# Completing h between its rows of four by SP's DMAs instead of VectorE's copies

### Which function is being tuned?

```python
def step(h, _):
    recon = conv2d(h, wt, HEADS)          # 3x3, padding 1
    nu = x / jnp.maximum(recon, EPS)
    h = h * conv2d(nu, wp, HEADS)
    h = h / jnp.maximum(h.sum(axis=1, keepdims=True), EPS)
    return (h, None)
h, _ = lax.scan(step, h, None, length=25)
```

### What was edited?

Before, VectorE copies the odd rows of one half of the partitions to the even rows of the other, in two copies of 64 partitions x 840 elements, right behind the normalisation. After, SP waits for the normalisation of the same pair and issues two DMAs from SBUF to SBUF instead. Each moves 64 partitions x 29 rows of 30 floats (120 bytes a row), over both groups of the pair in one access pattern; to make that pattern regular each group's h has one more row (HN = 30 rows of 30), which stays zero. TensorE's recon waits for a semaphore of its own for each image and pair, which the two DMAs raise by 32. SP's loads of x and stores of h at the ends of the halves now stand in the same loop.

```diff
--- before.py
+++ after.py
@@ -51,7 +51,7 @@
 NB = JB * IB
 ROW = 2 * IB
 NA = JA * ROW
-HN = JB * ROW
+HN = (JB + 1) * ROW
 IMG = 4
 ITERS = 25
 PAIRS = G // 2
@@ -827,10 +827,11 @@
         turned, mb_ready = sem("turned"), sem("mb_ready")
         x_loaded = [sem(f"x_loaded{b}") for b in range(IMG)]
         hs_stored = sem("hs_stored")
-        zeros_set, h_upper, h_ready = sem("zeros_set"), sem("h_upper"), sem("h_ready")
-        recon_full, recon_logged, y_ready, t_ready, nu0_ready, nu_ready, fan_ready = (
-            sem("recon_full"), sem("recon_logged"), sem("y_ready"), sem("t_ready"), sem("nu0_ready"), sem("nu_ready"),
-            sem("fan_ready"))
+        zeros_set, h_upper, h_lower = sem("zeros_set"), sem("h_upper"), sem("h_lower")
+        doubled = [[sem(f"doubled{b}_{k}") for k in range(PAIRS)] for b in range(IMG)]
+        recon_full, recon_logged, y_ready, t_ready, nu0_ready, nu_ready = (
+            sem("recon_full"), sem("recon_logged"), sem("y_ready"), sem("t_ready"), sem("nu0_ready"), sem("nu_ready"))
+        fan_ready = sem("fan_ready")
         update_full, update_used, gs_step = sem("update_full"), sem("update_used"), sem("gs_step")
         sum_full, sum_logged, ys_ready, ts_ready, rs_ready, norm_ready = (
             sem("sum_full"), sem("sum_logged"), sem("ys_ready"), sem("ts_ready"), sem("rs_ready"), sem("norm_ready"))
@@ -840,7 +841,7 @@
 
         def rows(b, g):
 
-            return windows(h[:, b, g, :])[:, :, 1::2, :]
+            return windows(h[:, b, g, :])[:, :, 1:JB:2, :]
 
         def fill_h(engine, b, g, upper):
 
@@ -854,6 +855,11 @@
         def final(m):
 
             return isinstance(m, int) and m // IMG % ITERS == ITERS - 1
+
+        def refills(m, b, k):
+
+            n = m // HALF * IMG + b
+            return b + 1 if n < IMG else IMG + (n - IMG) * PAIRS + k + 1
 
         def turn(f, m, b, d, *k):
 
@@ -888,21 +894,42 @@
                         sp.dma_start(x[q * GC:(q + 1) * GC, b, :, :],
                                      xb_d[image].rearrange("(g c) p n -> p c g n", c=GC)[n]).then_inc(x_loaded[b], 16)
 
-                for b in range(IMG):
-                    load(b, b)
-                for half in range(B // IMG):
-                    for b in range(IMG):
-                        m = (half + 1) * HALF - IMG + b
-                        if m + IMG < TURNS:
-                            sp.wait_ge(nu0_ready, PAIRS * m + PAIRS)
-                            load(b, (half + 1) * IMG + b)
-                    for b in range(IMG):
-                        m = (half + 1) * HALF - IMG + b
+                def reload(m, b):
+                    if final(m) and m + IMG < TURNS:
+                        sp.wait_ge(nu0_ready, PAIRS * m + PAIRS)
+                        load(b, m // HALF * IMG + b + IMG)
+
+                def store(m, b):
+                    if final(m):
                         sp.wait_ge(norm_ready, PAIRS * m + PAIRS)
                         for n, p in enumerate(A_POS):
                             q = a_block(*p)
-                            sp.dma_start(ha_d[half * IMG + b].rearrange("(g c) p n -> p c g n", c=GC)[n],
+                            sp.dma_start(ha_d[m // HALF * IMG + b].rearrange("(g c) p n -> p c g n", c=GC)[n],
                                          hs[q * GC:(q + 1) * GC, :, :]).then_inc(hs_stored, 16)
+
+                def double(m, b, k):
+                    if final(m):
+                        if m + IMG < TURNS:
+                            sp.wait_ge(h_lower, refills(m + IMG, b, k))
+                            sp.sem_inc(doubled[b][k], 32)
+                        return
+                    sp.wait_ge(norm_ready, m * PAIRS + k + 1)
+                    every = h[:, b, pair(k)].rearrange("p g (j w) -> p (g j) w", w=ROW)
+                    every = every[:, 0:2 * JB + 1]
+                    sp.dma_start(every[0:64, 2::2], every[64:128, 1::2][:, 0:JB]).then_inc(doubled[b][k], 16)
+                    sp.dma_start(every[64:128, 0:2 * JB:2], every[0:64, 1::2][:, 0:JB]).then_inc(doubled[b][k], 16)
+
+                def step(m, b, k):
+                    turn(double, m, b, -2, k)
+                    if k == PAIRS - 1:
+                        turn(store, m, b, -2)
+                        reload(m, b)
+
+                for b in range(IMG):
+                    load(b, b)
+                slots(sp, step)
+                store(TURNS - 2, IMG - 2)
+                store(TURNS - 1, IMG - 1)
                 sp.wait_ge(hs_stored, LOADS * B)
 
             @block.tensor
@@ -932,14 +959,15 @@
                 def recon(m, b, k):
                     u = m * PAIRS + k
                     wait(pe, nu_ready, u - 1)
-                    pe.wait_ge(h_ready, u + 1)
                     if isinstance(m, int) and m % HALF < IMG:
-                        n = m // HALF * IMG + b
-                        pe.wait_ge(h_upper, b + 1 if n < IMG else IMG + (n - IMG) * PAIRS + k + 1)
+                        pe.wait_ge(h_lower, refills(m, b, k))
+                        pe.wait_ge(h_upper, refills(m, b, k))
+                    else:
+                        pe.wait_ge(doubled[b][k], 8 * (m - b))
 
                     def moving(i, d):
                         at = (0, IB, IB - 1)[d]
-                        return h[:, b, 2 * k + i, :].rearrange("p (j w) -> p j w", w=ROW)[:, :, at:at + IB]
+                        return h[:, b, 2 * k + i, :].rearrange("p (j w) -> p j w", w=ROW)[:, 0:JB, at:at + IB]
                     conv(pr[(b * PAIRS + k) % 2][:, :, 0:NB].rearrange("p g (j i) -> p g j i", i=IB),
                          lambda i: ma[:, 2 * k + i, MID, :], lambda i: ma[:, 2 * k + i, SIDES, :], moving, recon_full)
 
@@ -1052,7 +1080,7 @@
                 def renew(m, b, k):
 
                     if final(m) and m + IMG < TURNS:
-                        n = IMG + (m // HALF * IMG + b) * PAIRS + k + 1
+                        n = refills(m + IMG, b, k)
                         pool.wait_ge(norm_ready, m * PAIRS + k + 1)
 
                         pool.wait_ge(nu0_ready, (m + 3) * PAIRS + k + 1)
@@ -1123,25 +1151,21 @@
                         V.tensor_tensor(windows(hs[:, pair(k)]), own, windows(r), ALU.mult).then_inc(norm_ready, 1)
                         if m + IMG < TURNS:
                             dve.wait_ge(norm_ready, PAIRS * m + k + 1)
-                            fill_h(V, b, pair(k), False).then_inc(h_ready, 1)
+                            fill_h(V, b, pair(k), False).then_inc(h_lower, 1)
                         return
                     V.tensor_tensor(own, own, windows(r), ALU.mult).then_inc(norm_ready, 1)
-
-                    dve.wait_ge(norm_ready, PAIRS * m + k + 1)
-                    every = windows(h[:, b, pair(k)])
-                    V.tensor_copy(every[0:64, :, 2::2, :], every[64:128, :, 1::2, :])
-                    V.tensor_copy(every[64:128, :, 0:JB - 1:2, :], every[0:64, :, 1::2, :]).then_inc(h_ready, 1)
 
                 for i in range(2 * G):
                     dve.wait_ge(turned, i + 1)
                     V.tensor_copy(mb[:, i // 2, i % 2, :], pr[i // 2 % 2][:, i % 2, 0:128]).then_inc(mb_ready, 1)
 
                 V.memset(h[0:64, :, :, 0:ROW], 0.0).then_inc(zeros_set, 1)
-                V.memset(h[64:128, :, :, HN - ROW:HN], 0.0).then_inc(zeros_set, 1)
-                dve.wait_ge(zeros_set, 2)
+                V.memset(h[0:64, :, :, JB * ROW:HN], 0.0).then_inc(zeros_set, 1)
+                V.memset(h[64:128, :, :, (JB - 1) * ROW:HN], 0.0).then_inc(zeros_set, 1)
+                dve.wait_ge(zeros_set, 3)
                 V.memset(h[:].rearrange("p b g (j i) -> p (b g j) i", i=IB)[:, :, IA:IB], 0.0).then_inc(zeros_set, 1)
                 for b in range(IMG):
-                    fill_h(V, b, slice(0, G), False).then_inc(h_ready, PAIRS)
+                    fill_h(V, b, slice(0, G), False).then_inc(h_lower, 1)
 
                 def step(m, b, k):
                     update(m, b, k)
```

### What did one profiled run look like?

The page is one execution under the profiler, slowest core; times in us unless marked ns, Lnnn a source line. Parts: engine busy times, 40 slices in busy tenths (PEclk is TensorE's granted clock), DMA queues, the critical chain, the costliest instruction groups (busy, mean ns, idle before and its releaser), DMA issues. The chain is left out here.

```text
span 5472.0 us, 71005 instructions
## 1 busy us (share of the span) xinstructions
PE 4913.0 (90%) x23730; PEld 2303.4 (42%) x23730; DVE 4838.1 (88%) x5917; ACT 4105.5 (75%) x4972; POOL 2777.7 (51%) x1767
## 2 busy tenths in 40 slices
PE   5899998778999999999999899999999999998699
PEld 3444444334444444444444444444444444443244
DVE  5888888579999999999999899999999999998453
ACT  2666666667888888888888788888888888887465
POOL 0222222255666666666666666666666666665232
PEclk8999999889999999999999999999999999999799
DMA  2111110030000000000000400000000000000431
GB/s 56 37 37 36 41 40 28 19 50 0 0 0 0 0 0 0 0 0 0 0 0 0 68 10 0 0 0 0 0 0 0 0 0 0 0 0 16 104 82 54
DMA packets 37764, 92.63 MB, mean 17 GB/s; under 512 B 19744, under 2 KB 32320, under 8 KB 32320
## 3 DMA queue, kind: packets, MB, share of 16 engines
q1 hardware_dynamic: 35904, 72.49, 6.1%
q10 hardware_dynamic: 1792, 19.27, 1.3%
HBM read 50.79 MB, written 40.28 MB: 17 GB/s over the span
## 5 line engine op out<-in xcount | busy, mean ns | idle before, releaser
L1031 POOL TENSOR_TENSOR nu<-x,y 128x870 f32<-128x870 f32 x600 | 1289.4, 2149 | 1452.0 <-ACT y L987 1446.7
L923 PE MATMUL pu<-nu,mb 128*64 128x392 f32 x4800 | 963.2, 515 | 289.2 <-DVE h L1102 287.7
L923 PE MATMUL pr<-h,ma 128*64 128x435 f32 x4800 | 1005.9, 531 | 19.6 <-DVE nu L1095 10.2
L983 ACT ACTIVATE y<-pr,cst 128x870 f32<-128x870 f32 x600 | 591.4, 986 | 558.7 <-PE pr L928 558.6
L928 PE MATMUL pr<-h,ma 128*64 128x435 f32 x4800 | 1004.1, 530 | 0.0
L928 PE MATMUL pu<-nu,mb 128*64 128x392 f32 x4800 | 958.3, 512 | 0.0
L923 PEld LDWEIGHTS pu<-nu,mb 128*64 128x64 f32 x4800 | 384.3, 134 | 814.6 <-issue 768.1
L1095 DVE SCALAR_TENSOR_TENSOR nu<-pr,nu 128x870 f32<-128x870 f32 x600 | 639.6, 1066 | 37.6 <-POOL nu L1031 17.0
L1132 DVE COPY h<-h 64x840 f32<-64x840 f32 x576 | 646.7, 1123 | 19.7
L1102 DVE TENSOR_TENSOR h<-h,pu 128x392 f32<-128x392 f32 x1200 | 621.3, 559 | 32.7 <-PE pu L928 14.8
L1090 DVE SCALAR_TENSOR_TENSOR pr<-pr,y 128x870 f32<-128x870 f32 x600 | 639.4, 1066 | 7.1 <-ACT y L987 7.1
(11 more groups left out here) (164 smaller groups left out, 5715.9 us busy)
## 6 DMA issues: line engine op xcount, KB each, us to landing
xb_scratch<-xp SPq DMA_DIRECT2D x8, 1305.0 KB, 6.1
x<-xb_scratch SPq DMA_DIRECT2D x64, 163.1 KB, 8.3
ha_scratch<-hs SPq DMA_DIRECT2D x64, 157.5 KB, 3.5
ha<-ha_scratch SPq DMA_DIRECT2D x8, 1260.0 KB, 12.4
xin<-in_x ACTq DMA_DIRECT2D x8, 1176.0 KB, 7.3
x<-in_x SPq DMA_DIRECT2D x8, 1176.0 KB, 7.3
x_scratch<-x SPq DMA_DIRECT2D x8, 1176.0 KB, 5.6
x<-x_scratch SPq DMA_DIRECT2D x8, 1176.0 KB, 7.9
```

Of the source, the lines that this page charges most:

```text
L923: nc.tensor.matmul(banks[half, i], middle(i)[:, half], moving(i, 0), start=True, stop=True, skip_group_check=True)
L983: nact(guess, psum, ACT.Relu, bias=const(Wt, "neg_eps", 128)).then_inc(logged, 1)
L1031: P.tensor_tensor(nu[:, (b * PAIRS + k) % NUB, :, 0, :], x[:, b, pair(k)], y[:, (b * PAIRS + k) % 2], ALU.mult).then_inc(nu0_ready, 1)
```

### What were the times without the change?

| what | value |
|---|---|
| time, median of 3 runs | 5472.7 us (5469.85 to 5478.53) |
| the profiled execution's own time | 5473.8 us |
| its span in the trace | 5472.0 us |
| granted clock of TensorE, mean over the span | 0.971 |
| busy share of the span, PE / DVE / ACT / POOL | 90% / 88% / 75% / 51% |
| DMA over the span | 92.63 MB, 17 GB/s |

### What was predicted before the run?

DVE, busy 6.29 of 6.48 us a step, bounds the loop; without 1.97 us of copies PE does, at 6.01 plus about 0.05 us: 240 us less, 5240 at full success, 5260 likeliest with waits for transfers, range 5190 to 6000.

### Faster or slower?

The edit saved 5.2% of the run time.

With the change the kernel took 5184.97 us (median of 4 runs, 5184.61 to 5186.61) against 5471.27 us before: ratio 0.9475, interval 0.9458 to 0.9491, 286 us less.

The account below looks back on a forecast made before the run.

Parts of the forecast that it names:

- the sum: In the loop, PE's 6.01 us plus about 0.05 of waits a step: 0.42 us less in 576 steps, 240 us.
- terms for waits: About 0.05 us a step of PE waits expected to remain; some steps waiting for transfers put likeliest at 5260, not 5240 us.
- full success: The whole kernel at 5240 us, if each of 576 loop steps became 0.42 us shorter.
- Runs of 120 bytes: On the DMA engines, 3712 runs a step at 10 to 17 ns take 2.3 to 3.9 us, fitting into 6 us.
- The time to land: Between normalisation and the image's next recon, both transfers need 4 to 6 us, with about 8 us of room.
- the slower way that the forecast feared: In the loop, both transfers land after some 12 us: step 7.3 us, kernel about 5950 us; chance of slower 0.42.
- The feared cost of issuing: At the DMA issue: 0.7 us for 96 runs; if issue grew with the runs, far worse than about 5950 us.

### Why the forecast had the direction right and the gain too small

**Main cause: VectorE set the step of the loop, and the copies were 1.97 us of its 6.29; without them TensorE's matmuls set it.** The step, one of 600, fell from 6.48 to 6.00 us, and TensorE, busy 93% of the loop before, is busy 99.8% of it after. Shown by the reverse: with both DMAs kept and the two copies put back on VectorE as copies to a tile that nobody reads, the kernel took 5461.7 us, within 15 us of the 5476.5 of before, so it was VectorE's time and not a wait for the copied rows. Of the 1.97 us only 0.48 became time, since TensorE needs 5.95 us a step: with the transfers left out altogether, so that h stays incomplete, TensorE was busy throughout and the kernel took 5156.7 us.

**The step that failed is the sum: its terms for waits were too large, and the first steps of the loop were missing.** The forecast took TensorE's 6.01 us of work a step, added 0.05 us for waits expected to remain, and so had 0.42 us less in each of 576 steps (those that have a copy), 240 us. It put full success at 5240 us, though 5473 - 240 is 5233, and added 20 us more for steps that wait for the transfers: a gain of 213 us, where 286 were measured. The runs leave no room for either wait. The step after is 6.00 us with every wait in it, and 5.95 without transfers; all that the transfers cost is 28 us, and it lies inside the 6.01 us, which were read as busy time and were already more than TensorE's work needs. So the step became 0.48 us shorter, 276 us in 576 steps.

The rest comes from the first steps. From the first normalisation to the thirteenth, 1182.2 to 1275.1 us of the kernel before, its two copies took 3.2 us a step and not 1.97:

```profile
L1132 DVE COPY h<-h 64x840 f32<-64x840 f32 x12 | 19.5, 1625 | 0.4
L1133 DVE COPY h<-h 64x840 f32<-64x840 f32 x12 | 19.2, 1599 | 0.2
```

These twelve steps went from 92.9 to 72.0 us, 15 us more than 0.48 us each, and the forecast had no term for that. Why the copies took longer there is not shown. The last twelve steps of each half of the images have no copy and did not become shorter (from their first normalisation to their last 80.1 and 49.8 us before, 82.1 and 51.7 after). By the busy times alone, 0.47 us in 576 steps, full success was 5202 us; the low end of the range, 5190, left 12 us for all else.

**Runs of 120 bytes: right.** A run is one row of one partition. 10 to 17 ns a run on one DMA engine was the estimate, 12.4 ns the measurement (a mean over all packets of the transfers); the DMA engines are busy 0.49 of the loop.

**The time to land: right in its need, wrong in its room, at a cost of at most the 28 us.** 4 to 6 us were forecast for both transfers, and 0.63 + 5.1 = 5.7 us were measured. But the room was put at 8 us, with the normalisation ending 10 us after its step's recon began. The trace shows one that ends at 2517.29 us in a step whose recon began at 2505.05, so 12.2 us in, after VectorE had waited 2.2 us for GpSimd's product; those of the steps before and behind it end 10.7 and 10.5 us in. Of three steps, 18.0 us, 5.8 are left for this pair. Its transfers land just in time. With a third DMA of 64 x 26 runs ahead of them the kernel took 5401.4 us, 216 us more, and the step 6.36 us. So the slower way that the forecast feared (a late landing stretches three steps by its lateness) exists, and the change stopped just short of it: for one of an image's three pairs, need and room were 5.7 and 5.8 us.

**The feared cost of issuing: not there.** 0.7 us had been read for an issue of 96 runs, and the forecast called growth with the runs far worse than the late landing. The issue of 1856 runs took 0.59 us for the first DMA and 1.05 us for the second.

**What the forecast had not seen: much of the copies' time was a wait for GpSimd.** A copy that meets nothing takes 0.59 us; the two took 1.12 and 0.85 on average before. With one copy left on VectorE and one DMA the kernel took 5275.5 us, although 4.3 + 1.0 us of VectorE had seemed to fit under TensorE's 6.0: the copy took 1.31 us, since it stood until GpSimd's product ended (2.05 us for a copy that started 0.44 us after that product, ending 0.45 us behind it). GpSimd's product became longer as well, 2.20 us on average against 2.05. With that copy replaced by a product of 1.03 us with one operand in PSUM, both were gone and the kernel took 5160.2 us; no run parts the two. The Trainium skill, page "SBUF — State Buffer", section "Who interferes with whom", says that a VectorE operation in a 2-port mode, as copies can be, and a GpSimd operation share a port pair, that whichever issues first has it for the whole instruction, and that the other fully blocks. This trace agrees, and both sides show (the copy's 2.05 us, and GpSimd's 2.50 instead of 2.04 us where the copy came first). The Trainium skill says in the same section of that page that DMAs do not contend with compute engines; the normalisation's 1020 ns with and without transfers agrees.

### What carries over to other kernels?

A gain by unloading the bounding engine is the distance to the next engine's work; where that work is read as busy time from the stage itself, look whether it already holds the waits before any are added (here 6.01 us read, 5.95 needed), and read the first and last steps of a loop by themselves. Before work is moved off VectorE, look whether it is work: the copy that met GpSimd could be rewritten here as a product that took 1.03 us each time, and one copy rewritten so beside one DMA was worth more (5160 us) than two DMAs (5185 us). Where a transfer replaces an operation in a pipeline, compare its landing with the shortest room of any step, not with that of the mean step.

### What did the runs show of the hardware?

- 1856 runs of 120 bytes from SBUF to SBUF landed 3.6 us after issue (median) with one such DMA a step; with two in a row the second landed after 5.1 us, and with a third of 1664 runs ahead of them the last after 6.0.
- A run of 120 bytes cost 12.4 ns of one DMA engine, one of 64 bytes 9.9 ns (means over all packets of the transfers).
- The issue of a DMA took 0.59 us for the first in a row, 0.91 for the second and 2.52 for the third (medians, three DMAs a step).
- A copy of 64 x 840 floats on VectorE took 0.59 us when it started before GpSimd's product, and 2.05 us when it started 0.44 us behind it; a product with one operand in PSUM took 1.03 us every time.
- TensorE ran at a granted clock of 1.00, the upper of its levels (2.4 GHz), in the loop while busy 93% before and 99.8% after.
